# A residual added through the diagonal of W instead of by an accumulating DMA

**Profile.** One profiled execution on the slowest core, in us unless ns is written; L12 is line 12 of the kernel. 1 busy time (PEld: TensorE's weight loads), 2 busy tenths in 40 slices (PEclk: granted clock), 3 DMA queues, 4 the chain that ended last, 5 costly groups with the idle time before them and its releaser, 6 DMA issues.

```text
span 725.6 us, 16199 instructions
## 1 busy us (share of the span) xinstructions
PE 717.0 (99%) x4623; PEld 667.0 (92%) x4623; DVE 615.2 (85%) x1035; ACT 341.9 (47%) x528; POOL 105.9 (15%) x149
## 2 busy tenths in 40 slices
PE   9899999999999999999999999999999999999997
PEld 8789999999999999999999999999999999999997
DVE  3999888889888888988888988888988888898875
ACT  4745444445444445544445554444545434554440
POOL 2701111111111101111101111101111110111110
PEclk9999999999999999999999999999999999999999
DMA  9538877878887787987787997778797678798653
GB/s 282 111 82 195 159 163 168 165 169 193 180 171 156 151 180 174 192 161 175 158 166 165 198 188 144 164 157 180 178 195 161 151 173 167 166 198 164 155 164 102
DMA packets 227816, 121.90 MB, mean 168 GB/s; under 512 B 206931, under 2 KB 207444, under 8 KB 227798
## 3 DMA queue, kind: packets, MB, share of 16 engines
q1 hardware_dynamic: 209794, 56.13, 38.8%
q0 software_dynamic: 18000, 65.54, 38.3%
q10 hardware_dynamic: 4, 0.01, 0.0%
HBM read 88.09 MB, written 33.55 MB: 168 GB/s over the span
## 4 chain that ended last, share of the span: by engine, by line
PE 95%; DVE 2%; SPq 1%; DMA 1%; ACT 0%; issue 0%; DVEq 0%
PE acc L739 18%; PE acc L736 18%; PE acc L733 18%; PE acc L721 12%; PE acc L723 12%; PE acc L725 12%; PE acc L772 2%; PE acc L767 2%; SPq L261 1%; DMA out_sb<-in_L_cond_W 1%; PE acc L829 1%; DVE TB_lo L674 0%; PE acc L819 0%; DVE TA_lo L674 0%; DVE TA_lo L526 0%
## 5 line engine op out<-in xcount | busy, mean ns | idle before, releaser
L736 PE MATMUL acc<-TA_lo,x_hi 128*128 128x272 f32 x1024 | 213.5, 290 | 0.0
L739 PE MATMUL acc<-TA_hi,x_lo 128*128 128x272 f32 x1024 | 213.2, 290 | 0.0
L733 PE MATMUL acc<-TA_hi,x_hi 128*128 128x272 f32 x1024 | 212.1, 288 | 1.0 <-DVE TB_lo L674 1.0
L733 PEld LDWEIGHTS acc<-TA_hi,x_hi 128*128 128x128 f32 x1024 | 169.8, 196 | 4.9 <-DVE TB_lo L674 1.5
L739 PEld LDWEIGHTS acc<-TA_hi,x_lo 128*128 128x128 f32 x1024 | 165.2, 196 | 0.0
L736 PEld LDWEIGHTS acc<-TA_lo,x_hi 128*128 128x128 f32 x1024 | 163.8, 195 | 0.0
L721 PE MATMUL acc<-TB_hi,x_hi 128*128 128x512 f32 x376 | 149.2, 397 | 0.0
L725 PE MATMUL acc<-TB_hi,x_lo 128*128 128x512 f32 x376 | 148.7, 396 | 0.0
L723 PE MATMUL acc<-TB_lo,x_hi 128*128 128x512 f32 x376 | 148.5, 395 | 0.0
L405 ACT ACTIVATE B_split<-B_raw 32x2048 fp32r<-32x2048 f32 x64 | 122.5, 1914 | 0.8
L391 ACT ACTIVATE x_hi<-x_turned 128x512 fp32r<-128x512 f32 x128 | 81.0, 633 | 68.1 <-PE acc L725 67.9
(11 more groups left out here) (87 smaller groups left out, 611.0 us busy)
## 6 DMA issues: line engine op xcount, KB each, us to landing
x_blk<-in_x SPq DMA_DIRECT2D x256, 128.0 KB, 5.8
out<-out_sb POOLq DMA_DIRECT2D x63, 512.0 KB, 3.7
out_sb<-in_x POOLq DMA_DIRECT2D x62, 512.0 KB, 6.1
A_raw<-in_L_cond_lora_As SPq DMA_DIRECT2D x128, 64.0 KB, 3.9
B_raw<-in_L_cond_lora_Bs SPq DMA_DIRECT2D x128, 64.0 KB, 2.1
W_lands<-in_L_cond_W SPq DMA_DIRECT2D x2, 1024.0 KB, 6.3
out_sb<-in_L_cond_W SPq DMA_DIRECT2D x1, 1024.0 KB, 5.4
held<-in_L_cond_W SPq DMA_DIRECT2D x1, 1024.0 KB, 8.8
```

Source lines behind the costliest of these rows:

```text
L733: pe.matmul(acc[:, at + n, 0:width], left(x_hi, i, kt), columns(i, 0, kt, n), start=start, stop=False, skip_group_check=True)
L736: pe.matmul(acc[:, at + n, 0:width], left(x_hi, i, kt), columns(i, 1, kt, n), start=False, stop=False, skip_group_check=True)
L739: last = pe.matmul(acc[:, at + n, 0:width], left(x_lo, i, kt), columns(i, 0, kt, n), start=False, stop=kt == KH - 1, skip_group_check=True)
```

**Old kernel.**

| | before |
|---|---|
| median of 3 runs | 727.32 us |
| profiled execution, its own time | 727.44 us |
| span of the profiled execution | 725.6 us |
| TensorE matmuls busy | 717.0 us (99%) |
| VectorE busy | 615.2 us (85%) |
| ScalarE busy | 341.9 us (47%) |
| GpSimd busy | 105.9 us (15%) |
| bytes moved, mean rate | 121.90 MB, 168 GB/s |
| accumulating DMAs `out_sb<-in_x` | 62 of 512 KB, 6.1 us to landing |
| stores `out<-out_sb` by GpSimd's queue | 63 of 512 KB, 3.7 us to landing |
| granted TensorE clock, mean | 0.999 |

**Reference program.**

```python
# x: (128, 64, 1024) f32; W: (1024, 1024); b: (1024,); lora_As: (32, 1024, 16); lora_Bs: (32, 16, 1024)
base_out = jnp.einsum('bti,oi->bto', x, W) + b
lora_h   = jnp.einsum('bti,bir->btr', x, lora_As[adapter_mapping])
lora_out = jnp.einsum('btr,bro->bto', lora_h, lora_Bs[adapter_mapping])
return x + base_out + lora_out * 2.0      # alpha / rank = 32 / 16
```

**Modification.** An identity is added to the diagonal quarters B11 and B22 while they lie in PSUM in the opening, by two negated constants multiplied with each other: `minus_ident`, and `minus_spread`, whose slices hold the identity's columns spread to the order in which the turned W lies. GpSimd builds `spread` in the room of `x_sum[:, 2]`, ScalarE negates it. The accumulating DMA and its semaphore go, a tile is stored once it is summed, and the last pair is summed from `held` as the others are, with its first quarter copied by ScalarE.

```diff
@@ -57,8 +59,9 @@
     BANK = 512
-    CONSTANTS = 10
+    CONSTANTS = 13
     IDENT_SET = 2
+    SPREAD_SET = 5
     WARM_UP = 11
@@ -109,8 +112,13 @@
         minus_ident = sb("minus_ident", [P, P], F32R)
+        minus_spread = sb("minus_spread", [P, E, E * P], F32R)
         bias_part = sb("bias_part", [P, 1])
         slots = sb("slots", [1, BATCHES], I32)
+        spread = x_sum[:, 2].rearrange("p u a b -> p (u a b)").rearrange("p (e c) -> p e c", e=E)
         acc = ctx.enter_context(nc.psum_tensor("acc", [P, 8, BANK], F32))
@@ -148,7 +156,6 @@
         B_loaded = sem("B_loaded")
-        added = [sem(f"added{n}") for n in range(2)]
         stored = [sem(f"stored{n}") for n in range(2)]
@@ -168,8 +175,6 @@
         sum_done = sem("sum_done")
-        x_rows_loaded = [sem(f"x_rows_loaded{n}") for n in range(2)]
-        x_rows_added = sem("x_rows_added")
         part_done = sem("part_done")
@@ -196,9 +201,7 @@
         LAST = PAIRS - 1
-        x_rows = x_blk[:, :, :, :, :].rearrange("p n u r k -> p n (u r k)")
         A_BANK, Z_BANK, V_BANK, X_BANK, S_BANK = 0, 2, 4, 6, 7
@@ -309,9 +312,6 @@
             windows(sp, window)
-            for n in range(2):
-                sp.wait_ge(x_turned_done, LAST * 2 + n + 1)
-                sp.dma_start(x_rows[:, n], tile_of(x_tiles, LAST, n)).then_inc(x_rows_loaded[n], 16)
             for h in range(2):
@@ -325,13 +325,10 @@
                 done[0] += 1
-            def add_x_and_store(p, n):
+            def store(p, n):
                 if n == 0:
                     pool.wait_ge(c11_done, p + 1)
                 pool.wait_ge(sum_done, p * SUMS + [C12_SUM, C22_SUM][n] + 1)
-                pool.dma_start(out_sb[:, n], tile_of(x_tiles, p, n), accum_op=ALU.add).then_inc(added[n], 16)
-                pool.wait_ge(added[n], p * 16 + 16)
                 pool.dma_start(tile_of(out_tiles, p, n), out_sb[:, n]).then_inc(stored[n], 16)
@@ -340,6 +337,13 @@
                                pattern=[[-1, P]], channel_multiplier=1).then_inc(constants_set, 1)
+            then()
+            pool.memset(spread[:, :, :], 0.0).then_inc(constants_set, 1)
+            for e in range(E):
+                then()
+                pool.affine_select(out=spread[:, e], in_=spread[:, e], compare_op=ALU.not_equal, fill=1.0,
+                                   base=e, pattern=[[-1, E * P]], channel_multiplier=E
+                                   ).then_inc(constants_set, 1)
             for where, value in (
@@ -356,6 +360,7 @@
             pool.wait_ge(constants_set, CONSTANTS)
+            pool.wait_ge(minus_done, 2)
             pool.wait_ge(x_turned_done, 2)
@@ -370,10 +375,8 @@
                 for n in range(2):
-                    add_x_and_store(p, n)
-            pool.wait_ge(c11_done, LAST + 1)
-            pool.wait_ge(sum_done, LAST * SUMS + C12_SUM + 1)
-            pool.dma_start(tile_of(out_tiles, LAST, 0), out_sb[:, 0]).then_inc(stored[0], 16)
+                    store(p, n)
+            store(LAST, 0)
             pool.wait_ge(stored[0], PAIRS * 16)
@@ -447,8 +450,7 @@
                     x_high(S2_T2, p + 1)
-                if not is_last(p):
-                    copy_c11(p)
+                copy_c11(p)
                 if exists(p + 1):
@@ -459,8 +461,11 @@
                 act.dma_start(B_raw[P - Q + n:P - Q + n + 1, 0, :], bias_dram).then_inc(bias_loaded, 16)
+            act.wait_ge(constants_set, SPREAD_SET)
+            nc.scalar.activation(minus_ident[:, :], ident[:, :], ACT.Copy, scale=-1.0).then_inc(minus_done, 1)
+            nc.scalar.activation(minus_spread[:, :, :], spread[:, :, :], ACT.Copy, scale=-1.0
+                                 ).then_inc(minus_done, 1)
             act.wait_ge(constants_set, CONSTANTS)
-            nc.scalar.activation(minus_ident[:, :], ident[:, :], ACT.Copy, scale=-1.0).then_inc(minus_done, 1)
             W_high(A11_B11, 0)
@@ -599,11 +604,6 @@
                                         ).then_inc(sum_done, 1)
-            def add_held(n, g, at):
-                rows = x_rows[:, n, OH * g:OH * (g + 1)]
-                nc.vector.tensor_tensor(rows, held[:, at], rows, ALU.add).then_inc(x_rows_added, 1)
             def last_window():
@@ -611,30 +611,20 @@
                 sum_g(LAST)
-                for n in range(2):
-                    dve.wait_ge(x_rows_loaded[n], 16)
-                dve.wait_ge(sum_done, LAST * SUMS + G_SUM + 1)
-                dve.wait_ge(copied, LAST * COPIES + P1_OUT + 1)
-                add_held(1, 0, P1_HELD)
-                add_held(0, 1, G_HELD)
-                add_held(1, 1, G_HELD)
                 h_split(LAST)
                 dve.wait_ge(product_done, LAST * PRODUCTS + S2_T2 + 1)
                 dve.wait_ge(stored[0], LAST * 16)
-                dve.wait_ge(x_rows_added, 3)
-                nc.vector.tensor_tensor(halves(out_sb[:, 0, OH:O]), two_banks(Z_BANK), halves(x_rows[:, 0, OH:O]),
+                dve.wait_ge(sum_done, LAST * SUMS + G_SUM + 1)
+                nc.vector.tensor_tensor(halves(out_sb[:, 0, OH:O]), two_banks(Z_BANK), halves(held[:, G_HELD]),
                                         ALU.add).then_inc(sum_done, 1)
-                dve.wait_ge(lora_done, LAST * 4 + L11 + 1)
-                nc.vector.tensor_tensor(halves(out_sb[:, 0, 0:OH]), two_banks(A_BANK), halves(x_rows[:, 0, 0:OH]),
-                                        ALU.add).then_inc(c11_done, 1)
                 dve.wait_ge(lora_done, LAST * 4 + L21 + 1)
                 dve.wait_ge(stored[1], LAST * 16)
-                nc.vector.tensor_tensor(halves(out_sb[:, 1, 0:OH]), two_banks(V_BANK), halves(x_rows[:, 1, 0:OH]),
+                nc.vector.tensor_tensor(halves(out_sb[:, 1, 0:OH]), two_banks(V_BANK), halves(held[:, P1_HELD]),
                                         ALU.add).then_inc(part_done, 1)
                 sum_12(LAST)
                 dve.wait_ge(lora_done, LAST * 4 + L22 + 1)
-                nc.vector.tensor_tensor(halves(out_sb[:, 1, OH:O]), two_banks(A_BANK), halves(x_rows[:, 1, OH:O]),
+                nc.vector.tensor_tensor(halves(out_sb[:, 1, OH:O]), two_banks(A_BANK), halves(held[:, G_HELD]),
                                         ALU.add).then_inc(part_done, 1)
@@ -824,12 +814,18 @@
                 pe.wait_ge(W_loaded[n], 16)
+                if n in (B11, B22):
+                    pe.wait_ge(minus_done, 2)
                 for kt in range(2 * h, 2 * h + 2):
 ...
                             ident[:, :], start=c == 0, stop=True, skip_group_check=True)
+                    if n in (B11, B22):
+                        u = kt // E
+                        last = pe.matmul(acc[:, W_BANK[i] + kt, E * P * u:E * P * (u + 1)], minus_ident[:, :],
+                                         minus_spread[:, kt % E], start=False, stop=True, skip_group_check=True)
                 return last
@@ -853,9 +849,6 @@
                 split(A11_B11, h)
-                if h == 0:
-                    pe.wait_ge(constants_set, CONSTANTS)
-                    pe.wait_ge(minus_done, 1)
                 take_off(S1_T1, A11_B11, h).then_inc(W_set, 1)
```

**Effect.** The kernel needs nearly the same time, 0.29% more.

| | before | after |
|---|---|---|
| median, 6 runs each | 727.36 us | 730.1 us (729.59 to 730.21) |
| ratio | | 1.0029 (95% interval 1.0017 to 1.0041) |
| span of the profiled execution | 725.6 us | 728.1 us |
| TensorE matmuls busy | 717.0 us | 717.7 us |
| GpSimd busy | 105.9 us | 51.6 us |

What follows compares the result with a forecast made beforehand. TensorE was taken to set the steady time, with 31 windows unchanged; 727.3 us plus 0.7 us in the opening and 0.0 us at the end gave 728.0 us, 8 times in 10 between 727.2 and 729.1 us.

Steps and rivals of the forecast that it cites:

- the accumulating transfers are on no path of the windows: Steady windows, 100 to 680 us: TensorE always busy, VectorE has 76 us slack; removing the transfers leaves 31 windows' time unchanged.
- the spread identity is built in time: Opening: GpSimd builds the operand by 3.8 us, ScalarE's negated copies end by 5.3 us, before TensorE turns W at 6.39.
- an identity matmul costs 0.12 us: Opening, TensorE: eight added matmuls of 256 columns, four each in B11 and B22, 0.12 us each, 0.48 us per quarter.
- The forecast's way to a slower kernel: Opening: switching between turning and new matmuls exposes eight weight loads, about 0.3 us each, 2.4 us, giving 730.4; slower 0.16.
- the products start 0.7 us later: Opening: 0.22 us left from the first quarter plus the second's whole 0.48 us delay the first product by 0.7 us.
- 0.22 us left over: Opening: the first 0.48 us partly fills TensorE's 0.26 us wait for W's third quarter at 16.52 us, leaving 0.22 us.
- the second quarter's 0.48 us: Opening: four new matmuls counted whole, as the chain over ScalarE and VectorE to the first product was taken without slack.
- the end costs nothing: End: C11's copy goes to idle ScalarE, three additions of held rows were early, last store the same: 0.0 us.

**Why the prediction was wrong.**

The main cause of the measured 2.7 us is the drain with which GpSimd closes the program. It starts when GpSimd's last store has landed, all engines wait for it, and it ran 5.21 us after the change against 2.72 us before. From 32 to 71 transfers issued by GpSimd's queue it grows by 0.0815 us for each, and in the kernels whose queue came to a 114th transfer it was short: the kernel before, with its 62 accumulating transfers, came to 125, the kernel after issues 63. With so many accumulating transfers kept in the kernel before that its queue issued 113, the drain was 6.23 us and the kernel took 731.12 us; with two more, 115, they were 2.27 us and 727.34 us. With all accumulating transfers taken out of the kernel before (its outputs then lack the residual), and W and the last pair as they were, the drain was 5.21 us and the kernel took 729.94 us, 1.0027 of before. With one store of the kernel after moved from GpSimd to SyncE, so that the drain ran under the last products, it took 726.89 us, 0.9978 of before.

The prediction, 728.0 us, was made of an opening 0.7 us longer, windows (one for each pair of tiles) that keep their time, and an end of 0.0 us.

- **That the accumulating transfers are on no path of the windows, and that leaving them out brings nothing there:** right. From the start of the first product to that of the last the two traces have 685.92 and 685.94 us, with 168 and 121 GB/s moved over the span.
- **That the spread identity is built in time:** right. It was expected at 5.3 us and was ready at 4.00 us; TensorE began to turn W at 6.38 us.
- **That an identity matmul costs 0.12 us:** right, or a little high. It is the difference of 1.06 us from one to the next and 0.94 us for the eight turning matmuls between them (by the starts alone the second of the two quarters took 4.34 us against 3.96, 0.10 us for each). The forecast's way to a slower kernel, the weight loads of these eight laid bare at 0.3 us each for 730.4 us in all, names about the time that was measured, but did not happen, and the 0.3 us was taken from no row: that this figure came near is luck.
- **That this makes the products start 0.7 us later:** the direction was right, the size was not. They started 0.32 us later (32.59 us against 32.27). TensorE's last matmul ahead of W's third quarter started 0.29 us later (16.15 us against 15.86), not 0.48, and the wait for that quarter, 0.26 us before, took it up: the quarter was turned from 16.53 us against 16.52, where the forecast had 0.22 us left over. Of the second quarter's 0.48 us, ScalarE and VectorE made good 0.16 us on the way to the first product, where no slack had been assumed. That is the difference of one pair of executions, and no run did the identity alone. In the other kernels TensorE waited for the third quarter between 0.3 and 2.3 us, and in the four of them that have the old opening VectorE came to its closing drain between 720.8 and 721.9 us, against 721.1 us before and 721.5 us after. So what the opening costs is not settled to better than some tenths of a us.
- **That the end costs nothing:** this is the step that failed. The forecast looked at the last copy, the last additions and the last store, and put what comes behind them at nothing. The additions did keep their place: the last one ended 3.61 us after the start of the last product in both traces. The trace of before had it otherwise already: SyncE was done at 724.5 us, and the span ended at 725.6 us, after a drain of GpSimd of 2.72 us. The forecast had no term for that drain, and so did not ask what half as many transfers in that queue (63 instead of 125) would do to it. The 2.5 us by which the drain grew are the whole difference of the two spans.

Not settled is what shortens the drain. With 113 transfers it was 6.23 us, less than the 9.28 us of the line that fits 32 to 71. If only the transfers from the 114th on counted, the line would give 0.2 us for 115, 1.0 us for 125 and 1.1 us for 126 of half the size (each store of the kernel after split in two); measured were 2.27, 2.72 and 1.21 us. In each of these last three kernels the queue held its 114th transfer for 1.2 to 2.6 us beyond what it had to wait for. In the three with 113, 115 and 125 transfers, many of them accumulating, it also held its 79th for 0.8 to 0.9 us. What it does there was not seen.

On such closing drains, the Trainium skill, "VectorE: DVE Perf Modes", section "The DRAIN you can't avoid", says that those of a program's preamble and postamble take about 12 ns, constant, on all five engines. The drains at the closing line here do not keep to that: SyncE's took 7 ns, but ScalarE's 0.2 to 0.6 us, VectorE's 0.7 us, TensorE's 2.3 us and GpSimd's 1.2 to 6.2 us. Whether they are of that sort the traces do not say; for this kernel the measurement decides.

**What to carry to other kernels.**

Read the end of the program by who arrives last at the meeting of all engines, and not by the last store: where GpSimd's queue has issued transfers, look for its closing drain (1.2 to 6.2 us in the ten kernels here, of which eight ended with it), and ask what a change in their number does to it: here half as many made it longer by 2.5 us. If a plain store is the last thing in that queue, give it to another engine's queue, so that the drain falls under work that is still running; that was worth about 3 us here, from 730.1 to 726.89 us. The Trainium skill, "DMA: Bandwidth & Descriptors", section "SWDGE vs HWDGE vs iDMA", has plain transfers issued by SyncE or ScalarE and leaves GpSimd those that accumulate, cast or are irregular; the run with the last store moved agrees.

**What the runs showed of the hardware.**

- GpSimd's closing drain grew with the number of transfers of its queue, not with their bytes or kind, from 32 to 71 transfers: 2.68 us for 32, 5.21 us for 63, 5.86 us for 71 with 8 accumulating, and 0.081 us more for a single one of 2 KB.
- At the 114th transfer the queue was held for 2.6, 1.3 and 1.2 us beyond its ordinary wait in three kernels, and the drain behind it was short (1.21, 2.72 and 2.27 us). With 113 transfers the drain was 6.23 us and the kernel took 1.0048 of before, with 115 it took 0.9995.
- With 50 or more accumulating transfers in the queue, its 79th transfer was held too, for 0.8 to 0.9 us; with each store split in two, 126 plain ones, it was not.
- Taking out more than a quarter of the traffic (121.90 to 88.33 MB) left TensorE's pace as it was, although the landing of a block of x fell from 5.8 to 3.6 us and that of A from 3.9 to 2.2 us.
